# Down product of a gated cross-attention layer: the 64-row tail in two row groups, output half first

**Profiler page.** The page is one execution under the profiler, slowest core; times in us unless marked ns, Lnnn a source line. Parts: engine busy times, 40 slices in busy tenths (PEclk is TensorE's granted clock), DMA queues, the critical chain, the costliest instruction groups (busy, mean ns, idle before and its releaser), DMA issues.

```text
span 629.7 us, 11308 instructions
## 1 busy us (share of the span) xinstructions
PE 607.2 (96%) x4478; PEld 444.2 (71%) x4478; DVE 482.2 (77%) x1045; ACT 197.9 (31%) x241; POOL 37.9 (6%) x67
## 2 busy tenths in 40 slices
PE   4999995999999999999999999999999999999997
PEld 4688874478674877568684786658775686848863
DVE  4297789457897868968699678978689687995771
ACT  0073324222144233332244222441343322442210
POOL 7032000000000100000000000001000000000000
PEclk9899999899999999999999999999999999999999
DMA  8999999040302222050220412031120500000001
GB/s 250 280 288 237 232 240 220 36 168 21 114 1 97 104 67 67 0 184 16 67 67 33 167 56 77 0 133 67 67 67 0 200 0 0 0 33 35 2 1 68
DMA packets 16023, 59.17 MB, mean 94 GB/s; under 512 B 3648, under 2 KB 3648, under 8 KB 14720
## 3 DMA queue, kind: packets, MB, share of 16 engines
q1 hardware_dynamic: 10672, 41.95, 18.3%
q0 software_dynamic: 5328, 16.91, 13.5%
HBM read 67.38 MB, written 8.39 MB: 120 GB/s over the span
## 4 chain that ended last, share of the span: by engine, by line
PE 93%; DVE 2%; DMA 2%; another core or an unknown queue 1%; ACT 0%; issue 0%; SPq 0%; POOL 0%
PE ps_down L432 25%; PE ps_up L410 23%; PE ps_gate L410 23%; PE ps_misc L368 9%; PE ps_misc L385 8%; PE ps_misc L396 2%; DMA ctxT<-ctx_t 2%; PE ps_gate L415 1%; DVE stats L528 0%; DVE x_row L586 0%; PE ps_down L375 0%; PE ps_misc L357 0%; ACT w_down L288 0%; DVE w_down L660 0%
## 5 line engine op out<-in xcount | busy, mean ns | idle before, releaser
L432 PE MATMUL ps_down<-w_down,hq 128*128 128x512 bf16 x704 | 158.8, 383 | 8.1 <-DMA w_down<-down_tail 7.8
L410 PE MATMUL ps_up<-qT,w_up 128*128 128x256 bf16 x1344 | 161.0, 273 | 1.1 <-ACT qT L296 1.1
L410 PE MATMUL ps_gate<-qT,w_gate 128*128 128x256 bf16 x1344 | 161.1, 273 | 0.0
L410 PEld LDWEIGHTS ps_up<-qT,w_up 128*128 128x128 bf16 x1344 | 130.8, 98 | 22.5 <-issue 5.6
L410 PEld LDWEIGHTS ps_gate<-qT,w_gate 128*128 128x128 bf16 x1344 | 131.1, 98 | 19.0 <-issue 4.2
L432 PEld LDWEIGHTS ps_down<-w_down,hq 128*128 128x128 bf16 x704 | 68.0, 99 | 90.3 <-DMA w_down<-down_tail 8.3
L305 ACT ACTIVATE act_sb<-ps_gate,fac 128x512 f32<-128x512 f32 x80 | 54.7, 685 | 206.3 <-DVE hq L647 148.9
L606 DVE SCALAR_TENSOR_TENSOR act_sb<-ps_up,fac,act_sb 128x512 f32<-128x512 f32 x80 | 59.9, 749 | 34.3 <-PE ps_up L410 28.6
L368 PE MATMUL ps_misc<-ctxT,xT 128*128 128x256 f32 x256 | 59.3, 391 | 4.3 <-DMA ctxT<-ctx_t 4.2
L632 DVE SCALAR_TENSOR_TENSOR act_sb<-hmag,act_sb 128x512 f32<-128x512 bf16 x88 | 60.5, 687 | 1.1
L642 DVE SCALAR_TENSOR_TENSOR hq<-hmag,act_sb 128x512 bf16<-128x512 bf16 x88 | 59.9, 681 | 0.0
(11 more groups left out here) (66 smaller groups left out, 395.5 us busy)
## 6 DMA issues: line engine op xcount, KB each, us to landing
x_row<-x SPq DMA_DIRECT2D x16, 512.0 KB, 5.2
xT<-x_t SPq DMA_DIRECT2D x8, 1024.0 KB, 4.8
ctxT<-ctx_t SPq DMA_DIRECT2D x16, 512.0 KB, 4.8
ctx_sb<-ctx SPq DMA_DIRECT2D x8, 1024.0 KB, 4.9
out<-x_row SPq DMA_DIRECT2D x14, 512.0 KB, 2.7
w_gate<-gate_main POOLq DMA_DIRECT2D x10, 512.0 KB, 32.2
w_up<-up_main POOLq DMA_DIRECT2D x10, 512.0 KB, 34.5
w_down<-down_main POOLq DMA_DIRECT2D x1, 2816.0 KB, 46.3
```

Of the source, the lines that this page charges most:

```text
L410: m = pe.matmul(bank[p % 2][:, i * SEQ:(i + 1) * SEQ], wt[:, p, k, i * P:(i + 1) * P], qT[:, w, k, :], start=(k == 0), stop=(k == KD - 1))
L432: m = pe.matmul(ps_down[g % 2][:, :], hq[:, k, t * P:(t + 1) * P], w_down[:, k, h * 512:(h + 1) * 512], start=(k == 0), stop=(k == KI - 1))
```

**Old kernel.**

| | us |
|---|---|
| median of 3 runs | 631.51 (631.0 to 631.93) |
| span of the profiled execution | 629.7 |
| TensorE matmuls busy | 607.2 (96%) |
| VectorE busy | 482.2 (77%) |
| ScalarE busy | 197.9 (31%) |
| down matmuls (L432), 704 | 158.8 |
| gate or up matmuls (L410), 16 of them on the chain | 1.75 |
| zeroing of the weights' padding (L229), GpSimd, once | 0.95 |
| subtract pass of the rounding (L642), 128x512, mean of one | 0.681 |
| exponent pass (L621), 128x512, mean of one | 0.420 |

**Reference program.**

```python
x = x + jnp.tanh(g_xattn[0]) * _L0_xattn_ref(ctx_4096, ctx_4096, _layernorm(x, axis=-1))
x = x + jnp.tanh(g_ffn[0]) * _L0_ffn_ref(_layernorm(x, axis=-1), gate_w, up_w, down_w, ...)

def _L0_ffn_ref(x, gate_w, up_w, down_w, ...):
    gate_out = _fake_quant_fp8_linear(x, gate_w, gate_in_scale, gate_w_scale)
    up_out = _fake_quant_fp8_linear(x, up_w, up_in_scale, up_w_scale)
    hidden = jax.nn.silu(gate_out) * up_out
    return _fake_quant_fp8_linear(hidden, down_w, down_in_scale, down_w_scale)
```

**Modification.** The tail block of `hq` now holds the first 128 tokens on partitions 0 to 63 and the other 128 on partitions 64 to 127, with the tail weights loaded on both halves. Silu and the product of the tail are done in two pieces of 64x128, and the rounding passes of the last pair take 384 columns instead of 512. The tail's four matmuls of 128 rows become two pairs of 64 rows, the two of a pair in different row groups and different banks. The groups are now ordered by output half first, and token half second; the second pair opens the sum of group 3 before group 2 is closed. The zeroing of the padding is gone.

```diff
             def store(b, t, odd):
-                sp.wait_ge(s_out, NG * b + HALVES * (t + 1))
+                sp.wait_ge(s_out, NG * b + TT + t + 1)
...
-            pool.memset(w_down[DTAIL:P, KI - 1, :], 0.0).then_inc(s_pad, 1)
-            pool.wait_ge(s_pad, 1)
...
-            pool.dma_start(w_down[0:DTAIL, KI - 1, :], down_tail).then_inc(s_wd[1], 16)
+            for u in range(TT):
+                pool.dma_start(w_down[u * DTAIL:(u + 1) * DTAIL, KI - 1, :], down_tail).then_inc(s_wd[1], 16)
...
-                    act.activation(act_sb[0:DTAIL, p % 2, SEQ:2 * SEQ], ps_gate[p % 2][0:DTAIL, SEQ:2 * SEQ],
-                                   ACT.Silu, scale=fac[0:DTAIL, 2:3]).then_inc(s_silu, 1)
+                    for t in range(TT):
+                        last = act.activation(act_sb[t * DTAIL:(t + 1) * DTAIL, p % 2, SEQ:SEQ + P],
+                                              ps_gate[p % 2][0:DTAIL, SEQ + t * P:SEQ + (t + 1) * P],
+                                              ACT.Silu, scale=fac[0:DTAIL, 2:3])
+                    last.then_inc(s_silu, 1)
...
             def down(b, g, k0, k1):
-                t, h = divmod(g, HALVES)
-                if k0 == 0 and (g >= 2 or not first(b)):
+                h, t = divmod(g, TT)
+                if k0 == 0 and g != 3 and (g >= 2 or not first(b)):
                     pe.wait_ge(s_out, NG * b + g - 1)
...
-                    m = pe.matmul(ps_down[g % 2][:, :], hq[:, k, t * P:(t + 1) * P],
-                                  w_down[:, k, h * 512:(h + 1) * 512], start=(k == 0), stop=(k == KI - 1))
+                    m = pe.matmul(ps_down[t][:, :], hq[:, k, t * P:(t + 1) * P],
+                                  w_down[:, k, h * 512:(h + 1) * 512], start=(k == 0 and g != 3), stop=(k == KI - 2 and t == 1))
...
+            def down_tail_rows(b, h):
+
+                if h == 0:
+                    pe.wait_ge(s_hq, PAIRS * b + PAIRS)
+                if h == 1:
+                    pe.wait_ge(s_out, NG * b + 2)
+                for t in range(TT):
+                    m = pe.matmul(ps_down[t][:, :], hq[t * DTAIL:(t + 1) * DTAIL, KI - 1, 0:P],
+                                  w_down[t * DTAIL:(t + 1) * DTAIL, KI - 1, h * 512:(h + 1) * 512],
+                                  start=(t == 1 and h == 1), stop=(t == 0))
+                    if t == 0:
+                        m.then_inc(s_down, 1)
...
-                down(b, 0, KI - 4, KI)
-                down(b, 1, KI // 2, KI)
+                down(b, 0, KI - 4, KI - 1)
+                down_tail_rows(b, 0)
+                down(b, 1, KI // 2, KI - 1)
...
-                down(b, 2, 0, KI)
+                down(b, 2, 0, KI - 1)
+                down_tail_rows(b, 1)
                 if following:
                     q_transposes(a, 2)
-                down(b, 3, 0, KI)
+                down(b, 3, 0, KI - 1)
...
-                    v = act_sb[0:DTAIL, p % 2, SEQ:2 * SEQ]
-                    dve.scalar_tensor_tensor(out=v, in0=ps_up[p % 2][DTAIL:2 * DTAIL, SEQ:2 * SEQ],
-                                             scalar=fac[0:DTAIL, 3:4], in1=v, op0=ALU.mult, op1=ALU.mult)\
-                        .then_inc(s_h, 1)
+                    for t in range(TT):
+                        v = act_sb[t * DTAIL:(t + 1) * DTAIL, p % 2, SEQ:SEQ + P]
+                        last = dve.scalar_tensor_tensor(
+                            out=v, in0=ps_up[p % 2][DTAIL:2 * DTAIL, SEQ + t * P:SEQ + (t + 1) * P],
+                            scalar=fac[t * DTAIL:(t + 1) * DTAIL, 3:4], in1=v, op0=ALU.mult, op1=ALU.mult)
+                    last.then_inc(s_h, 1)
...
-                v = act_sb[:, p % 2, :]
-                at["sum"] = mark(dve.scalar_tensor_tensor(out=v, in0=hmag[:, p % 2, :], scalar=ROUND, in1=v,
+                v = act_sb[:, p % 2, 0:width(p)]
+                at["sum"] = mark(dve.scalar_tensor_tensor(out=v, in0=hmag[:, p % 2, 0:width(p)], scalar=ROUND, in1=v,
                                                           op0=ALU.mult, op1=ALU.add))
```

More of the change, by code:

```diff
@@ L109, in gated_xattn_ffn @@
         s_store = [sem(f"out_stored{t}") for t in range(TT)]
-        s_pad = sem("padding_zeroed")
         s_ident = sem("identity_zeroed")
@@ L430, in down @@
                     if g == 0 and k == KI // 2:
-                        pe.wait_ge(s_wd[1], 32)
-                    m = pe.matmul(ps_down[g % 2][:, :], hq[:, k, t * P:(t + 1) * P],
-                                  w_down[:, k, h * 512:(h + 1) * 512], start=(k == 0), stop=(k == KI - 1))
-                if k1 == KI:
+                        pe.wait_ge(s_wd[1], 48)
+                    m = pe.matmul(ps_down[t][:, :], hq[:, k, t * P:(t + 1) * P],
+                                  w_down[:, k, h * 512:(h + 1) * 512], start=(k == 0 and g != 3), stop=(k == KI - 2 and t == 1))
+                if k1 == KI - 1 and t == 1:
                     m.then_inc(s_down, 1)
+            def down_tail_rows(b, h):
[9 more added lines that the diff above has]
+                        m.then_inc(s_down, 1)
             keep_warm(WARM[0])
@@ L448, in _ @@
             keep_warm(WARM[5])
-            pe.wait_ge(s_pad, 1)
             def row(b, following):
@@ L599, in _, with width @@
             at = {}
+            def width(p):
+                return 2 * SEQ if p < FULL else SEQ + P
             def hidden_product(b, p):
@@ L612, in hidden_product @@
                                              op0=ALU.mult, op1=ALU.mult)
-                    v = act_sb[0:DTAIL, p % 2, SEQ:2 * SEQ]
-                    dve.scalar_tensor_tensor(out=v, in0=ps_up[p % 2][DTAIL:2 * DTAIL, SEQ:2 * SEQ],
-                                             scalar=fac[0:DTAIL, 3:4], in1=v, op0=ALU.mult, op1=ALU.mult)\
-                        .then_inc(s_h, 1)
+                    for t in range(TT):
[4 more added lines that the diff above has]
+                    last.then_inc(s_h, 1)
             def hidden_exponent(b, p):
                 dve.wait_ge(s_h, PAIRS * b + p + 1)
-                high = act_sb[:, p % 2, :].bitcast(u16).rearrange("p (n two) -> p n two", two=2)[:, :, 1]
-                at["exponent"] = mark(dve.tensor_scalar(hmag[:, p % 2, :].bitcast(u16), high, 0x7F80, 0x0040,
+                high = act_sb[:, p % 2, 0:width(p)].bitcast(u16).rearrange("p (n two) -> p n two", two=2)[:, :, 1]
+                at["exponent"] = mark(dve.tensor_scalar(hmag[:, p % 2, 0:width(p)].bitcast(u16), high, 0x7F80, 0x0040,
                                                         ALU.bitwise_and, ALU.bitwise_or))
@@ L625, in hidden_range @@
                 need(at["exponent"])
-                m = hmag[:, p % 2, :]
+                m = hmag[:, p % 2, 0:width(p)]
                 at["magnitude"] = mark(dve.tensor_scalar(m, m, 1.5 * MIN_NORMAL, 1.5 * 2.0 ** 8, ALU.max, ALU.min))
@@ L630, in hidden_add @@
                 need(at["magnitude"])
-                v = act_sb[:, p % 2, :]
-                at["sum"] = mark(dve.scalar_tensor_tensor(out=v, in0=hmag[:, p % 2, :], scalar=ROUND, in1=v,
+                v = act_sb[:, p % 2, 0:width(p)]
+                at["sum"] = mark(dve.scalar_tensor_tensor(out=v, in0=hmag[:, p % 2, 0:width(p)], scalar=ROUND, in1=v,
                                                           op0=ALU.mult, op1=ALU.add))
             def hq_pair(p):
-                return hq[:, 2 * p:2 * p + 2, :].rearrange("p a n -> p (a n)")
+                return hq[:, 2 * p:2 * p + 2, :].rearrange("p a n -> p (a n)")[:, 0:width(p)]
             def hidden_subtract(b, p):
@@ L641, in hidden_subtract @@
                 need(at["sum"])
-                at["rounded"] = mark(dve.scalar_tensor_tensor(out=hq_pair(p), in0=hmag[:, p % 2, :], scalar=-ROUND,
-                                                              in1=act_sb[:, p % 2, :], op0=ALU.mult, op1=ALU.add))
+                at["rounded"] = mark(dve.scalar_tensor_tensor(out=hq_pair(p), in0=hmag[:, p % 2, 0:width(p)], scalar=-ROUND,
+                                                              in1=act_sb[:, p % 2, 0:width(p)], op0=ALU.mult, op1=ALU.add))
             def hidden_clip(p):
```

**Forecast.** The prediction took TensorE, busy 96% of the span, as the bound. It summed 631.5 + 0.3 (pairs) - 1.3 (quantising chain) + 0.2 to about 630.6 us, range 627.8 to 633.2.

**Outcome.** The edit cost 0.95% of the run time.

The changed kernel takes 637.38 us (median of 4, 637.21 to 638.07) and the kernel before 631.39 us on the same chip; the ratio is 1.0095, with a 95% interval of 1.008 to 1.0109. The change makes the kernel slower by about 6 us. The profiled execution has a span of 636.2 us, against 629.7 before, with a mean granted clock of 0.988 against 0.989.

The account below looks back on a forecast made before the run.

Parts of the forecast that it names:

- Which waits count: Down product: TensorE runs without a break, busy 96% of the span, so only its time and waits count.
- The pairs, +0.3 us: Tail matmuls: pairing saves 3.5 us over 8 rows, tile-shape switches at 16 blocks cost 3.8 us; about +0.3 us.
- the rival that a lone pair doesn't overlap: Tail pairs in row groups: they save nothing and the switches remain, about 634.0 us; no own chance, slower 0.22.
- The quantising chain, -1.3 us: VectorE's chain before the last quantised pair: shorter passes, longer split product; 0.2 to 0.35 us a row back, about -1.3 us.
- The first row, 0 to +0.5 us: Tail-weight wait in first row: second copy adds about 0.6 us, missing memset (0.95 us) lets queue start earlier; 0 to +0.5.
- The wait for two residuals ahead of the second pair: New wait in front of the second tail pair: it finds both residuals done; no term in the sum.

Follow-up runs that it names:

- the 0.5 MB case: Changed kernel with the 0.5 MB reload of residual tile 0 issued ahead of the 1 MB load of the transposed input; 638.93 us, ratio 1.0117.

**Why the prediction was wrong.**

It said 630.6 us (627.8 to 633.2), with 0.22 for slower; measured were 637.38 us.

The main cause of the loss is that the store of the first token tile waits one output group longer. With the output half outermost, the first tile is complete after the third group and not after the second; its store goes out 3.31 us before the next row begins and not 7.03 us (row 6 of 0 to 7). The buffer's reload, the statistics on VectorE, VectorE's first products and in the end TensorE's third gate product are late in turn. With that one wait changed in the kernel before, and nothing else, the kernel took 638.33 us against 631.58 us (ratio 1.0106), as much as the whole change loses (1.0095).

- **Which waits count: this step failed.** The prediction held that TensorE is busy without a break in the down stretch, so that "only TensorE's time and its waits count where the change acts". It looked for waits inside that stretch, and there it was right: from the last up matmuls to the last residual the last row takes 20.07 us for 20.08 before. The changed number in the store's wait was in the diff and had no term in the sum, which so put the path from the store over the reload and VectorE to TensorE at nothing; the runs put it at 6 to 7 us. The page before had the hint: the statistics already waited 8.1 us in 6 waits for the load of x, so a delay of 3.3 us in its issue (from 3.58 to 0.32 us ahead of the row) had to show on VectorE. The waits themselves cost nothing: with the reload of x issued ahead of the load of the transposed input in the kernel before, they fell to 0.8 us and the time stayed at 631.11 us (631.14 before). There were 2.43 us between the end of VectorE's first product and the gate product that waits for it. The statistics start 3.62 us later in row 6, more than that, and the row is 1.87 us longer: 1.24 us at the gate product, 0.46 us at the scores, and the rest at the means.
- **The pairs, +0.3 us: the mechanism was right, the sum too small to be measured.** A pair was taken to run at once, and the change of tile shape to cost about 0.24 us a block. Both matmuls of a pair together took 0.39 us where each lasts at least 0.386 us, so the rival that a lone pair doesn't overlap did not come true. With the pairs alone, in the old order, the kernel took 631.26 us against 631.58 us (ratio 0.9985 to 1.0003, which is -0.9 to +0.2 us, just short of the +0.3); that kernel left out the tail's part of one output half, at the same number of matmuls. One group of 21 full matmuls and a pair took 5.01 us, one of 21 alone 4.53 us: 0.48 us for a lone pair, of which about 0.26 us is put down to the switch. The Trainium skill, "TensorEngine Tiling (Array Packing)", section "Key Properties", says that changing the tiling mode, and not just the tile, drains TensorE; the trace fits this, with that 0.26 us.
- **The quantising chain, -1.3 us: mis-sized.** The passes did get shorter (the add pass on 384 columns 0.56 us for 0.69 us). But the product in two pieces takes 0.72 us for 0.49 us, silu's two pieces 0.72 us for 0.46 us, and in the last row VectorE waits 0.30 us for them. From the first product to the last clip the chain of the last row takes 4.06 us (614.33 to 618.39) where it took 4.11 us (607.50 to 611.61). In row 5, which has such a wait of TensorE, it takes 4.47 us for 4.52 us. TensorE's weight loads waited 2.9 us behind it in all, for 3.2 us: 0.3 us came back and not 1.3.
- **The first row, 0 to +0.5 us: not refuted.** The wait for the tail weights is 7.3 us for 7.8, and row 1 starts 0.49 us later. The five kernels that leave this part as it was start row 1 between 131.19 and 132.00 us, and the three that have the second copy between 132.14 and 132.41 us. That points to a small loss, but the spread of 0.8 us among the five is larger than the 0.49 us.
- **The wait for two residuals ahead of the second pair: right.** In the last row the second residual is done at 624.23 us, and the second pair starts at 627.98 us without a wait.

What stays open is how a version with the output half outermost could be made as fast as the kernel before. Reloading in half tiles took 645.51 us, and issuing x ahead of the transposed input took 638.93 us; in both a store that was issued 0.8 or 0.9 us behind the 1 MB load took long, and the reload of x had to wait for it.

**What to carry to other kernels.**

When the order of output groups changes, follow each buffer past the engine that fills it: which group completes the tile, when its store can go out, when the buffer comes free, who first reads what is loaded into it. A consumer that already waits a little for a load (here 8.1 us in 6 waits) says that any further delay of the load will delay the consumer. Then look how much room lies between the consumer's result and the engine that sets the time: here it was 2.43 us, and the delay was 3.62 us. Small matmuls packed side by side pay for a change of tile shape. A block of one pair just breaks even here. For a block of eight pairs, as in the up projection, an estimate from the rows is a gain: eight times 0.11 us saved for about 0.24 us of switching.

**What the runs showed that was not expected.**

A 0.5 MB store that is issued close behind a 1 MB load on the same queue takes much longer than one that isn't. It took 7.13 us from the issue of the store to the issue of the reload that waits for it, against 2.86 us (497.19 to 500.05) in the kernel before, where the 1 MB load was issued 4.8 us ahead. Halving the store to 0.25 MB didn't help: behind the same load it took 5.73 us in row 6 and 8.31 us in row 3. Whether the order on the queue or the sharing of the DMA engines does this is not shown. In the 0.5 MB case they moved 205 to 410 GB/s between 503 and 509 us; in row 3 with the half tiles only 16 to 33 GB/s between 287 and 290 us, while that store was still under way.

A second cost of a longer wait showed with the half tiles only: behind 3.47 us of standing still TensorE's granted clock was 0.50 for about 3 us, and 16 matmuls took 3.19 us for 1.75 us. In the changed kernel the longest such wait was 1.1 us, and the granted clock stayed at 1.00 behind it.
